# A graph network layer with a mixture of experts: two blocks of programs made one, the first expert's weight splits moved into layer two, table one-hots by broadcast

## The chip, the cores and the metric

One core of a Trainium2 chip. The metric is the device time of one execution in microseconds. Times of the kernel before: 776.9, 775.08 and 777.89 us, median 776.9.

## The reference

```python
def gcn(x, row, col, W, b, n):
    h = x @ W
    deg = segment_sum(ones, col, n)
    dis = where(deg > 0, rsqrt(deg), 0.0)
    return segment_sum(h[row] * (dis[row] * dis[col])[:, None], col, n) + b

x = x + gcn(relu(gcn(layernorm(x), ...W1, b1)), ...W2, b2)       # 1250 x 512, 20000 edges and loops
z = layernorm(x)
val, idx = top_k(z @ router_w.T + router_b, 2)                   # 8 experts
cw = sum over k of softmax(val)[k] * one_hot(idx[k])
h = z @ fc1_w.T + fc1_b                                          # 8 x (2048, 512)
a = silu(h[:1024]) * h[1024:]
out = x + sum over e of cw[e] * (a @ fc2_w[e].T + fc2_b[e])      # 8 x (512, 1024)
```

All arrays are float32.

## The kernel before, in words

**Two blocks.** `graph_block` and `expert_block` each write one program for each of the five engines (PE, ScalarE = ACT, DVE, POOL, SP) into a block of their own. At the end of a block all engines meet; the second block's programs start together. The expert block's buffers are allocated where the graph block's were, so it may write none of them before that meeting. What both use (`raw`, `xg`, `xres`, `tok_i`, `next_i`, `gstart`, PSUM) is allocated outside.

**Graph part.** Edges are counted into a dense matrix by products of one-hots, then both layers are dense products with it. A float32 product with full precision is made of three fast ones: an upper half `hi` (a copy of the value in the format fp32r, made by ACT) and a lower half `lo` (value minus `hi`, made by DVE), multiplied as hi x hi, lo x hi and hi x lo. Layer two (`aggregate2`, L603) has ten rounds m, one for each tile of 128 nodes: PE makes twenty products into one of two banks, DVE adds the result to the residual (`xres`, L1011), takes the layer norm (L805 to L1023, with a root on ACT, L646), SP stores the normed tile to `rows_dram` (L337) and the residual to `out` (L339). PE transposes tile m - 2 (L417), ACT copies it out (L753), PE makes the router's logits of tile m - 3 (L616), and DVE picks the two best of tile m - 4 (`choose`, L991 to L994). Before its round m, PE waits for the residual sum of round m - 2.

**Table.** Behind layer two DVE works out for every node and choice a slot: a tile of 128 rows and a place in it, sorted by expert. For each of 20 (choice, node tile) pairs it makes two one-hots (L1064 `at_place`, 128 x 128; L1065 `in_tile`, 128 x 35, times the node's number), and PE multiplies them into a table of node numbers (L638, 20 products in one bank). DVE turns the table into indices (`next_i` L1073, `tok_i` L1075). POOL gathers the first tile's rows by an indirect DMA (L402) when all rows and routing weights (`cw`, stored by SP at L342 and L344) are in `rows_dram`.

**Expert part.** Eight experts, each a loop over its tiles of 128 gathered rows; 24 tiles in all here. An expert's weights are six chunks of 128 x 2048 (1 MB), four of fc1 and two of fc2; nine places hold chunks in a ring. SP loads chunks, ACT makes the upper halves (`whi`, L1335), DVE the lower halves (`wlo`, L1387), in place of the raw values. The first expert's six chunks are loaded during layer two (L333), but split in the expert block: DVE copies the upper halves 0 and 1 (L1441), ACT makes 2 to 5, and DVE all six lower halves ahead of its first tile. For later experts chunks 0 to 2 are split ahead of the last tiles of the expert before, and DVE makes lower halves 3 to 5 within the first tile, between the steps of that tile. At the block's start SP issues the biases of experts 0 and 1 (L1185, L1188) and chunks 0 to 2 of expert 1 (L1192).

A tile on PE (L1262 transposes, L1282 products, 12 for each chunk): chunks 0 to 3 of fc1, within chunk 3 the transposes of the first half of `a`, chunk 4, the transposes of the second half, those of the next tile's rows, chunk 5. On DVE: the last tile's bias add (L1375), gate 0 (L1393), up 0 and its product with the silu (L1398, L1402), gate 1, the lower half of `a` 0 (L1406), up 1 and its product, lower half of `a` 1, lower half of the next rows (L1368). POOL gathers the rows of the tile after next (L1228) and adds the finished tile to `out` by a scatter DMA (L1221). The order on each engine is written by hand; semaphores carry every dependency.

```python
            for c in range(2):
                chunk_in(v, 0, c)
                v.tensor_copy(chunk(upper(0, c)), loaded(0, c)).then_inc(hi_dve, 1)
            v.wait_ge(x_loaded, 16)
            keep_next_w()
            set_next(2)
            lower_x(1)
            for c in range(CH):
                lower_chunk(0, c)
            for e in range(EX):
                first, last = tiles(v, e)
                tile(e, first, True)
```

Of the kernel before, what the change touches and what calls it, by code (L numbers as in the profile page):

```python
# [63 lines left out]
def build(nc, x, src, dst, W1, b1, W2, b2, rw, rb, wall, fc1b, fc2b, out):  # L64
    rows_dram = nc.dram_tensor("expert_inputs", (N + P, ROW), F32).ap()

    with ExitStack() as ctx:
# [19 lines left out]
        with nc.sbuf_tensor("raw", [P, CH, CW], F32) as raw:  # L87
            pass

# [5 lines left out]
        graph_block(nc, ctx, locals())  # L95
        expert_block(nc, ctx, locals())


def graph_block(nc, outer, env):
    x, src, dst, W1, b1, W2, b2, rw, rb, wall, out = (env[k] for k in (  # L100
        "x", "src", "dst", "W1", "b1", "W2", "b2", "rw", "rb", "wall", "out"))
    ident, xres, raw, tok_i, xg, next_i, gstart, ps = (env[k] for k in (
        "ident", "xres", "raw", "tok_i", "xg", "next_i", "gstart", "ps"))
    raw_in, rows_stored, next_set, x_loaded, out_stored, rows_dram = (env[k] for k in (
        "raw_in", "rows_stored", "next_set", "x_loaded", "out_stored", "rows_dram"))

    with ExitStack() as ctx:
        def sb(name, shape, dt):
            return ctx.enter_context(nc.sbuf_tensor(name, shape, dt))

        def sem(name):
            return ctx.enter_context(nc.semaphore(name))
# [17 lines left out]
        stat_s = at("stat_s", [P, ET, P], BF16, 0)  # L130
        h1hi = at("h1hi", [P, KD, NP], F32R, 0)
        h1lo = at("h1lo", [P, KD, NP], F32R, KD * NP * 4)
        dis_bc = at("dis_bc", [P, NP], F32, 2 * KD * NP * 4)
        sel = at("sel", [DB, 2 * P - DB], F32, 2 * KD * NP * 4 + NP * 4)

        CT = at("CT", [P, NT, NP], F32R, CT_AT)
        CTx = at("CTx", [P, NT, NP], F32, CT_AT)
        early = CT_AT
        hot_dlo = at("hot_dlo", [P, ET, DB], BF16, early)
        early += 64 * -(-ET * DB * 2 // 64)  # L140
        hot_blk = at("hot_blk", [P, ET, ND], BF16, early)
        early += 64 * -(-ET * ND * 2 // 64)
        apart = at("apart", [P, 2, ACT_BATCH, P], FP16, early)
        early += 2 * ACT_BATCH * P * 2
        step4 = 64 * -(-ET * 4 // 64)
        src_i, dst_i, slo_i, shi_i, dlo_i, dhi_i, blk_i = (
            at(n, [P, ET], I32, early + q * step4)
            for q, n in enumerate(("src_i", "dst_i", "slo_i", "shi_i", "dlo_i", "dhi_i", "blk_i")))
        nslo, place_f, dst_f = (at(n, [P, ET], F32, early + q * step4)
                                for q, n in enumerate(("nslo", "place_f", "dst_f"), 7))  # L150
        slo_f, dlo_f, dhi_f = (at(n, [P, ET], FP16, early + q * step4)
                               for q, n in enumerate(("slo_f", "dlo_f", "dhi_f"), 10))

        hhi = at("hhi", [P, NT, D], F32R, H_AT)
        hlo = at("hlo", [P, NT, D], F32R, H_AT + NT * D * 4)

        Wg = at("Wg", [P, KD, D], F32, W_AT)
        Wlo = at("Wlo", [P, KD, D], F32R, W_AT)
        Whi = at("Whi", [P, KD, D], F32R, W_AT + CW * 4)
        xn = at("xn", [P, 2, D], F32, XN_AT)  # L160
        xnT = at("xnT", [P, 2, KD, P], F32, XN_AT + 2 * D * 4)
        h1T = at("h1T", [P, 3, D], F32, XN_AT)

        hot = at("hot", [P, EG, HOTW], BF16, HOT_AT)
        key = at("key", [P, ET], F32, HOT_AT + EG * HOTW * 2)
        iota = at("iota", [P, HOTW], FP16, HOT_AT + EG * HOTW * 2 + step4)
        diag = at("diag", [P, 8, P], F32, HOT_AT)
        xn1 = at("xn1", [P, 4, D], F32, HOT_AT)

        wts = sb("wts", [P, TOP, NT], F32)  # L170
        slot = sb("slot", [P, TOP, NT], I32)
        part_i = sb("part_i", [P, 2, TOP, NT], I32)
        part_f = sb("part_f", [P, 2, TOP, NT], F32)
        token = sb("token", [P, NT], F32)
        iota_g = sb("iota_g", [P, GT], FP16)
        pad_row = sb("pad_row", [P, 1], F32)


        at_place = at("at_place", [P, TOP, NT, P], FP16, CT_AT)
        in_tile = at("in_tile", [P, TOP, NT, GT], FP16, CT_AT + TOP * NT * P * 2)  # L180
        cw = sb("cw", [P, NT, EX], F32)
        pad_at = sb("pad_at", [P, GT], F32)
        b2_bc = sb("b2_bc", [P, D], F32)
        blk_at = sb("blk_at", [P, NB], F32)
        blk_end = sb("blk_end", [P, NB], F32)
        weight = sb("weight", [P, 2, 2], F32)
        ends = sb("ends", [P, 2, 2], F32)
        used = sb("used", [P, 2, 3, NB], F32)
        lim = sb("lim", [2 * NB, 1], F32)
        lim_row = sb("lim_row", [1, 2, NB], F32)  # L190
        degs = sb("degs", [DB, ND], F32)
        eye_b = sb("eye_b", [P, P], BF16)
        zero_b = sb("zero_b", [P, 1], BF16)
# [109 lines left out]
        def all_rows_stored(eng):  # L303
            for i in range(4):
                eng.wait_ge(rows_stored[i], 16 * len(range(i, NT, 4)))
# [1195 lines left out]
```

## Time and profile before

| what | value |
|---|---|
| median of three runs | 776.9 us |
| the profiled execution's own time | 777.02 us |
| its span | 775.2 us |
| granted TensorE clock, mean | 0.961 |
| PE busy | 707.8 us, 91% |
| PEld (weight loads) busy | 542.7 us, 70% |
| DVE busy | 484.8 us, 63% |
| ACT busy | 265.9 us, 34% |
| POOL busy | 102.2 us, 13% |
| DMA moved | 85.66 MB |

One execution, taken by the hardware profiler. Times are us from the start of the span unless marked ns; `L1387` is line 1387 of the kernel before. In a timeline row stand the start, the duration, the engine, the line, the operation, the tile written and those read, and in brackets how long the engine stood idle before it and what ended that. A row with "x6" merges six instructions. The ends of PE's products are modelled. The granted clock is 1.00 at 2.4 GHz and 0.50 at 1.2 GHz.

### The profile page before, as it was taken

The numbers are of one execution on the slowest core, as the hardware profiler recorded it, in microseconds if no ns is written. First come the engines' busy times: TensorE is split into PE (matmuls) and PEld (weight loads), VectorE is DVE, ScalarE is ACT, GpSimd is POOL, SyncE is SP. The second block draws the span as 40 slices with busy tenths as digits, with TensorE's granted clock in tenths as the row PEclk, the third lists the DMA queues.
The fourth block names the chain that finished last, engine by engine and source line by source line (L and its number), as shares of the span: only waits on it lengthen the run. The fifth ranks groups of instructions, "written<-read, shape, count | busy, mean of one in ns | idle before, by whom it ended". The sixth has DMA issues, their size and how long they took to land.

```text
span 775.2 us, 10826 instructions
## 1 busy us (share of the span) xinstructions
PE 707.8 (91%) x3555; PEld 542.7 (70%) x3555; DVE 484.8 (63%) x995; ACT 265.9 (34%) x379; POOL 102.2 (13%) x83
## 2 busy tenths in 40 slices
PE   3876999799999995779999999999999999999993
PEld 1533545488987883567888887788878788888882
DVE  6888779723328668765468468467777785365432
ACT  5574122233420112442144154144555552141121
POOL 3000000000000000222111222122222232111111
PEclk9998999989999996689999999999999999999997
DMA  6000010000008320722291491576675842242111
GB/s 237 2 0 0 1 38 18 2 1 1 1 2 332 142 97 24 276 65 41 54 376 44 117 343 21 192 264 224 225 256 193 294 154 41 49 169 42 27 27 28
DMA packets 22970, 85.66 MB, mean 110 GB/s; under 512 B 4458, under 2 KB 4714, under 8 KB 15760
## 3 DMA queue, kind: packets, MB, share of 16 engines
q1 hardware_dynamic: 17216, 71.62, 24.5%
q0 software_dynamic: 5712, 13.48, 9.0%
q8 instruction: 26, 0.43, 0.2%
q14 instruction: 16, 0.13, 0.0%
HBM read 72.85 MB, written 12.24 MB: 110 GB/s over the span
## 4 chain that ended last, share of the span: by engine, by line
PE 55%; DVE 2%; issue 0%; ACT 0%; DVEq 0%; POOL 0%; POOLq 0%; ACTq 0%
PE ps L1282 51%; PE ps L1262 5%; DVE wlo_a L1387 1%; POOL out L1221 0%; DVE xlo L1368 0%; DVE ysb L1375 0%; ACT xhi L1330 0%; ACT ysb L1326 0%; DVE a L1402 0%; ACT t L1341 0%; DVEq L1457 0%; DVEq L1177 0%; DVEq L1176 0%; DVEq L1373 0%; DVE row_i L1436 0%
## 5 line engine op out<-in xcount | busy, mean ns | idle before, releaser
L1282 PE MATMUL ps<-whi,xlo 128*128 128x512 f32 x384 | 108.6, 405 | 0.0
L1282 PE MATMUL ps<-whi,xhi 128*128 128x512 f32 x384 | 105.6, 397 | 0.7 <-ACT xhi L1330 0.7
L1343 ACT ACTIVATE ahi<-ps 128x512 fp32r<-128x512 f32 x48 | 28.8, 600 | 168.2 <-PE ps L1262 168.2
L1282 PEld LDWEIGHTS ps<-whi,xhi 128*128 128x128 f32 x384 | 72.7, 190 | 18.0 <-ACT xhi L1330 1.1
L1282 PEld LDWEIGHTS ps<-whi,xlo 128*128 128x128 f32 x384 | 71.6, 192 | 15.0
L949 DVE TENSOR_SCALAR hot<-iota,key 128x640 bf16<-128x640 f16 x208 | 66.8, 381 | 16.1 <-PE ps L530 12.0
L1387 DVE TENSOR_TENSOR wlo_a<-raw,whi 128x2048 fp32r<-128x2048 f32 x33 | 74.3, 2285 | 1.5 <-ACT whi L1335 1.4
L1228 POOL DMA_INDIRECT xg<-expert_inputs,next_i x25 | 40.5, 1618 | 260.2 <-DVE next_i L1382 260.2
L1282 PE MATMUL ps<-wlo_a,xhi 128*128 128x512 f32 x256 | 71.2, 400 | 0.0
L530 PE MATMUL ps<-hot,stat_s 128*128 128x320 bf16 x416 | 67.5, 309 | 3.1 <-issue 0.7
L1221 POOL DMA_INDIRECT out<-ysb,row_i x25 | 53.1, 2123 | 97.9 <-ACT ysb L1326 97.9
L1406 DVE TENSOR_TENSOR alo<-ps,ahi 128x512 fp32r<-128x512 f32 x48 | 33.1, 691 | 51.2 <-ACT ahi L1343 51.2
L1282 PE MATMUL ps<-whi,alo 128*128 128x512 f32 x192 | 58.3, 404 | 0.0
L1282 PEld LDWEIGHTS ps<-wlo_a,xhi 128*128 128x128 f32 x256 | 49.4, 193 | 11.8
L1335 ACT ACTIVATE whi<-raw 128x2048 fp32r<-128x2048 f32 x31 | 56.9, 1905 | 0.0
L530 PEld LDWEIGHTS ps<-hot,stat_s 128*128 x416 | 34.8, 100 | 30.3 <-issue 17.5
L1393 DVE TENSOR_TENSOR t<-ps,bias 128x512 f32<-128x512 f32 x48 | 33.0, 688 | 35.2 <-PE ps L1282 35.2
L1282 PE MATMUL ps<-whi,ahi 128*128 128x512 f32 x192 | 55.0, 408 | 0.0
L1398 DVE TENSOR_TENSOR a<-ps,bias 128x512 f32<-128x512 f32 x48 | 33.1, 689 | 33.3 <-PE ps L1282 33.3
L435 PE MATMUL ps<-Wg,xnT 128*128 128x512 f32 x80 | 41.1, 654 | 6.9 <-ACT xnT L662 4.2
L1282 PE MATMUL ps<-wlo_a,ahi 128*128 128x512 f32 x152 | 41.6, 396 | 0.0
L1282 PEld LDWEIGHTS ps<-whi,alo 128*128 128x128 f32 x192 | 36.2, 189 | 7.5
(211 smaller groups left out, 1031.1 us busy)
## 6 DMA issues: line engine op xcount, KB each, us to landing
raw<-in_wall SPq DMA_DIRECT2D x33, 1024.0 KB, 5.9
raw_b<-in_wall SPq DMA_DIRECT2D x15, 1024.0 KB, 6.1
bias<-in_fc1b SPq DMA_DIRECT2D x8, 1024.0 KB, 8.1
xres<-in_x SPq DMA_DIRECT2D x3, 768.0 KB, 6.3
expert_inputs<-xn SPq DMA_DIRECT2D x9, 256.0 KB, 2.3
out<-xres SPq DMA_DIRECT2D x9, 256.0 KB
Wg<-in_W SPq DMA_DIRECT2D x2, 1024.0 KB, 8.0
bias<-in_fc2b SPq DMA_DIRECT2D x8, 256.0 KB, 8.4
```

The costliest lines, as they stand in the source:

```text
L435: return pe.matmul(bank(H_BANKS[t]), xnT[:, t % 2, k, :], Wg[:, k, :], start=(k == 0), stop=(k == KD - 1))
L530: mm = pe.matmul(o[:, 0:HOTW // 2], of_source, hot[:, j, half * HOTW // 2:(half + 1) * HOTW // 2], start=False, stop=False, skip_group_che ...
L949: v.tensor_scalar(hot[:, j, :], iota[:, :], key[:, j:ET][:, bass.ds(i, 1)], float(-HOTW * b), ALU.subtract, ALU.is_equal).then_inc(hot_mad ...
L1221: pool.indirect_dma_start(out, bass.IndirectOffsetOnAxis(row_i[:, :], 0), ysb[:, :], None, compute_op=ALU.add).then_inc(y_added, 16)
L1228: pool.indirect_dma_start(xg[:, :], None, rows_dram, bass.IndirectOffsetOnAxis(next_i[:, :], 0)).then_inc(x_loaded, 16)
L1262: tr = pe.transpose(to[:, k * P:(k + 1) * P], of[:, k * P:(k + 1) * P], ident[:, :])
L1282: mm = pe.matmul(o, l[:, k, :], w(e, c)[:, k, :], start=start and n == 0, stop=stop and n == len(steps) - 1)
L1335: act.activation(chunk(upper(e, c)), loaded(e, c), ACT.Copy).then_inc(hi_act, 1)
L1387: v.tensor_tensor(chunk(lower(e, c)), loaded(e, c), chunk(upper(e, c)), ALU.subtract)\
L1393: v.tensor_tensor(t1[:, q, :], bank(2 * q), bias[:, e % 2, q, 0, :], ALU.add)\
L1398: v.tensor_tensor(a[:, q, :], bank(2 * q + 1), bias[:, e % 2, q, 1, :], ALU.add)\
L1406: v.tensor_tensor(alo[:, q, :, :].rearrange("p k n -> p (k n)"), bank(4 + q), ahi[:, q, :, :].rearrange("p k n -> p (k n)"), ALU.subtract)\
```

## The change

`build` now opens one block; each engine's program of it is the graph part's followed by the expert part's. All buffers have their own place in one plan: the nine places of raw, lower and upper chunks lie in the arena, over `CT` (counts) and `hhi`/`hlo` (layer two's features) where these are done with in time. `t1`, `a`, `alo`, `ysb` and the second biases lie over `xres`. Only the waits written out in the programs are left between the parts.

```diff
+        graph = graph_block(nc, ctx, locals())
+        experts = expert_block(nc, ctx, locals())
+        block = ctx.enter_context(nc.Block())
+
+        @block.vector
+        def _(v):
+            graph["vector"](v)
+            experts["vector"](v)
...
+        def first_upper(act, c):
+            act.wait_ge(raw_in[c], 16)
+            act.activation(whi_flat(c), raw[c][:, :], ACT.Copy).then_inc(hi_act, 1)
+
+        def first_lower(v, c):
+            v.wait_ge(hi_act, c + 1)
+            v.tensor_tensor(wlo_flat(c), raw[c][:, :], whi_flat(c), ALU.subtract).then_inc(lo_dve, 1)
```

ScalarE and DVE in the graph part, layer two's loop over m and what follows it:

```diff
             for m in range(NT):
...
                 if 2 <= m < NT - 1:
                     copy_xn1T(m - 2)
+                if m in (4, 5):
+                    first_upper(act, m - 4)
             copy_xn1T(NT - 2)
             copy_xn1T(NT - 1)
             act.preload_act_table(ACT.Exp)
+            act.wait_ge(agg2_ps, NT)
+            first_upper(act, 2)
             act.wait_ge(var_made, 6 + NT)
             act.activation(mx[:, 1, :], mx[:, 0, :], ACT.Exp).then_inc(root_made, 1)
             act.preload_act_table(ACT.Silu)
+            for c in range(3, CH):
+                first_upper(act, c)
...
                 v.tensor_scalar(xn1[:, m % 4, :], xres[:, m, :], mv[:, m, 0:1], rs[:, m:m + 1],
                                 ALU.subtract, ALU.mult).then_inc(xn_made, 1)
+                if m in (6, 7):
+                    first_lower(v, m - 6)
```

The table, on DVE and PE:

```diff
-            for n in range(TOP * NT):
-                k, t = n // NT, n % NT
-                v.tensor_scalar(at_place[:, k, t, :], iota_p[:, :], part_f[:, 1, k, t:t + 1], None, ALU.is_equal)
-                v.tensor_scalar(in_tile[:, k, t, :], iota_g[:, :], part_f[:, 0, k, t:t + 1], token[:, t:t + 1],
-                                ALU.is_equal, ALU.mult).then_inc(spots_made, 1)
+            over = lambda a, n: a.unsqueeze(2).to_broadcast([P, NT, n])
+            for k in range(TOP):
+                link(v.tensor_tensor(in_tile[:, 0, k, :, :], iota_g[:, :].unsqueeze(1).to_broadcast([P, NT, GT]),
+                                     over(part_f[:, 0, k, :], GT), ALU.is_equal))
+                v.tensor_tensor(in_tile[:, 1, k, :, :], in_tile[:, 0, k, :, :], over(token[:, :], GT), ALU.mult)
+                v.tensor_tensor(at_place[:, k, :, :], iota_p[:, :].unsqueeze(1).to_broadcast([P, NT, P]),
+                                over(part_f[:, 1, k, :], P), ALU.is_equal).then_inc(spots_made, 1)
             v.tensor_scalar(gstart[0:1, 0:EX], base[0:1, :], 1.0 / P, None, ALU.mult)
...
-                pe.wait_ge(spots_made, n + 1)
-                mm = pe.matmul(bank(1)[:, 0:GT], at_place[:, k, t, :], in_tile[:, k, t, :],
+                pe.wait_ge(spots_made, k + 1)
+                mm = pe.matmul(bank(1)[:, 0:GT], at_place[:, k, t, :], in_tile[:, 1, k, t, :],
                                start=(n == 0), stop=(n == TOP * NT - 1))
```

The expert part. On SP, behind the stores of `cw`:

```diff
+            sp.wait_ge(agg2_ps, NT)
             sp.wait_ge(out_stored, 16 * NT)
             load_bias(0)
             load_bias(1)
             for c in range(RING - CH):
                 load_chunk(1, c)
+            sp.wait_ge(table_made, 1)
             for e in range(EX - 1):
```

On POOL; the graph part's gather of the first tile's rows is dropped there:

```diff
-            pool.dma_start(ysb[0:1, :], rows_dram[0:1, 0:D]).then_inc(y_added, 16)
             pool.wait_ge(out_stored, 16 * NT)
+            pool.wait_ge(zero_out, 32)
+            pool.dma_start(ysb[0:1, :], rows_dram[N:N + 1, 0:D]).then_inc(y_added, 16)
+            for i in range(4):
+                pool.wait_ge(rows_stored[i], 16 * len(range(i, NT, 4)))
+            pool.wait_ge(cw_stored, 32)
+            load_x(1)
             pool.wait_ge(xT_ps, 1)
             load_x(2)
```

On DVE and ScalarE:

```diff
-            for c in range(2):
-                chunk_in(v, 0, c)
-                v.tensor_copy(chunk(upper(0, c)), loaded(0, c)).then_inc(hi_dve, 1)
+            first_lower(v, 2)
+            v.wait_ge(out_stored, 16 * NT)
+            v.wait_ge(table_made, 1)
             v.wait_ge(x_loaded, 16)
             keep_next_w()
             set_next(2)
             lower_x(1)
-            for c in range(CH):
-                lower_chunk(0, c)
...
-                late = new and e > 0
-                if late:
+                if new:
                     lower_chunk(e, 3)
                 gate(0)
-                if late:
+                if new:
                     lower_chunk(e, 4)
                 up(0)
...
             copy_x(1)
-            for c in range(2, CH):
-                upper_chunk(0, c)
```

## Rows read from the trace of the kernel before

**Rows 1.** busy us of each engine in four stretches, granted TensorE clock, DMA share, GB/s

```profile
222.00:293.00 71.00, 68.65 (x353) 57.77 (x351) 43.74 (x142) 9.97 (x24) 0.00 (x0) 1.00 0.42 156
317.20:322.30 5.10, 5.05 (x13) 4.00 (x14) 5.07 (x4) 5.10 (x3) 2.97 (x1) 0.53 0.89 280
328.97:333.92 4.95, 0.00 (x1) 0.00 (x0) 4.70 (x6) 1.24 (x2) 0.37 (x1) 0.83 0.55 228
345.07:763.00 417.93, 417.93 (x1932) 336.46 (x1931) 259.70 (x387) 156.63 (x179) 86.16 (x46) 1.00 0.46 146
```

**Rows 2.** the chain of waits, in order of time: start, us, what

```profile
317.92 6.84 DVE wlo_a L1387 x4
...
360.68 12.08 PE ps L1282 x52
378.83 12.09 PE ps L1282 x52
```

**Rows 3.** timeline of PE, DVE and ACT around the first tile's start: start us, us, what

```profile
314.62 1.94 PE L1262 MATMUL ps<-ident,xg 128*128 128x128 f32 x8 [5.29 <-PEq L107]
317.25 2.07 PE L1282 MATMUL ps<-whi,xhi 128*128 128x512 f32 x4 [0.69 <-ACT xhi L1330]
322.28 1.09 PE L1282 MATMUL ps<-whi,xhi 128*128 128x512 f32 x4
...
317.83 13.29 DVE L1387 TENSOR_TENSOR wlo_a<-raw,whi 128x2048 fp32r<-128x2048 f32 x6
...
317.09 7.31 ACT L1335 ACTIVATE whi<-raw 128x2048 fp32r<-128x2048 f32 x4
```

**Rows 4.** timeline of DVE in the table stage

```profile
301.74 0.26 DVE L1064 TENSOR_SCALAR at_place<-iota_p,part_f 128x128 f16<-128x128 f16 x1
302.10 0.25 DVE L1064 TENSOR_SCALAR at_place<-iota_p,part_f 128x128 f16<-128x128 f16 x1
...
309.65 0.16 DVE L1073 SCALAR_TENSOR_TENSOR next_i<-ps,pad_at 128x1 int32<-128x1 f32 x1
```

**Rows 5.** DVE groups by shape, 0 to 125 us: busy us, mean ns

```profile
L949 DVE TENSOR_SCALAR hot<-iota,key 128x640 bf16<-128x640 f16 x138 | 44.4, 381 | 13.9 <-PE ps L530 10.9 <-PEq L503 0.8 <-issue 0.6
L810 DVE TENSOR_TENSOR hot_blk<-iota,dhi_f 128x3200 bf16<-128x3200 f16 x2 | 7.0, 3478 | 0.0
L810 DVE TENSOR_TENSOR hot_dlo<-iota,dlo_f 128x2560 bf16<-128x2560 f16 x2 | 5.6, 2812 | 0.0
```

**Rows 6.** weight loads: nine in a row (timeline); the table's (L638, ns min/median/max)

```profile
298.64 0.46 PEld L631 LDWEIGHTS ps<-mem_b,ones_b 128*128 128x128 bf16 x9
...
L638 PEld LDWEIGHTS ps<-in_tile,at_place x20: 102/104/106, 302.2 to 309.1; 128*128 128x128 f16 x20
```

**Rows 7.** timeline of POOL: the gathers of the first and second tile's rows

```profile
310.73 1.16 POOL L402 DMA_INDIRECT xg<-expert_inputs,next_i  x1 [301.73 <-DVE next_i L1073]
...
318.05 2.97 POOL L1228 DMA_INDIRECT xg<-expert_inputs,next_i  x1 [2.09 <-DVE next_i L1382]
```

**Rows 8.** us to landing of the gathers issued at 310.73, 318.05 and 545.12

```profile
xg<-expert_inputs,next_i POOLq DMA_INDIRECT x1, 3.5
xg<-expert_inputs,next_i POOLq DMA_INDIRECT x1, 8.9
xg<-expert_inputs,next_i POOLq DMA_INDIRECT x1, 8.5
```

**Rows 9.** SP's last store; all transfers 314 to 332; the hardware queue 314 to 345

```profile
300.59 0.58 SPq L344 DMA_DIRECT2D expert_inputs<-cw  x1
...
314.00:332.00 18.00, 13.66 (x48) 10.62 (x48) 17.28 (x13) 7.98 (x6) 3.98 (x4) 0.78 0.88 335
...
q1 hardware_dynamic: 1008, 5.77, 48.7%
```

**Rows 10.** timeline of DVE in layer two: two residual sums

```profile
277.95 0.75 DVE L1011 SCALAR_TENSOR_TENSOR xres<-ps,dis,xres 128x512 f32<-128x512 f32 x1 [1.61 <-PE ps L603]
...
283.86 0.75 DVE L1011 SCALAR_TENSOR_TENSOR xres<-ps,dis,xres 128x512 f32<-128x512 f32 x1 [1.62 <-PE ps L603]
```

More of the change, by code:

```diff
@@ L94, in build @@
         out_stored = sem("out_stored")
[L95 to L112, printed above, removed]
+        agg2_ps = sem("agg2_ps")
+        table_made = sem("table_made")
+        hi_act = sem("hi_act")
+        lo_dve = sem("lo_dve")
+        cw_stored = sem("cw_stored")
+        zero_out = sem("zero_out")
         CT_AT = CH * CW * 4
@@ L139, in graph_block @@
[L139 to L148, printed above, removed]
@@ L292, in graph_block @@
-        bank = lambda i: ps[:, i, :]
-        flat = ps[:, :, :].rearrange("p b n -> p (b n)")
-        def block_bounds(engine, b):
-            _, v = nc.values_load_multi_w_load_instructions(
-                rng_i[0:1, b:b + 4, :].rearrange("p b q -> p (b q)"), engines=[engine], min_val=0, max_val=LAST,
-                bass_reorder=False,
-                skip_runtime_bounds_check_because="no edge lies in a group from LAST on")
-            return [(nc.s_assert_within(v[2 * q], 0, LAST - 1, skip_runtime_bounds_check_because="under the end"),
-                     v[2 * q + 1]) for q in range(4)]
@@ L405, in _ @@
+            experts["gpsimd"](pool)
         @block.tensor
         def _(pe):
[L408 to L418 removed]
@@ new lines, in aggregate1 @@
+                    if n >= 2:
+                        pe.wait_ge(agg1_scaled, n - 1)
+                    for i in range(2 * NT):
+                        k, part = i % NT, (hhi, hlo)[i // NT]
+                        if n == 0:
+                            pe.wait_ge((hhi_made, hlo_made)[i // NT], k + 1)
+                        mm = pe.matmul(bank(3 + n % 2)[:, 0:hi - lo], view(part[:, k, j * P:(j + 1) * P]),
+                                       counts[:, k, lo:hi], start=(i == 0), stop=(i == 2 * NT - 1))
@@ new lines, in _ @@
+        either(large, aggregate2)
+        pe.wait_ge(mem_made, 1)
+        mem = mem_b[:, :, :].rearrange("p t e -> p (t e)")
+        for t in range(NT):
+            mm = pe.matmul(bank(5)[:, 0:EX], ones_b[:, :], mem_b[:, t, :], start=(t == 0),
+                           stop=(t == NT - 1))
+        mm.then_inc(sums_ps, 1)
+        pe.matmul(bank(2)[:, 0:NT * EX], below[:, :], mem, start=True, stop=False, skip_group_check=True)
+        for s in range(1, NT):
+            mm = pe.matmul(bank(2)[:, s * EX:NT * EX], ones_b[:, :], mem[:, 0:(NT - s) * EX],
+                           start=False, stop=(s == NT - 1), skip_group_check=True)
@@ new lines, in expert_block, with loaded, upper, lower @@
+    alo_made = sem("alo_made")
+    y_ps = sem("y_ps")
+    y_sum = sem("y_sum")
+    y_out = sem("y_out")
+    w_kept = sem("w_kept")
+    y_added = sem("y_added")
+    rows_set = sem("rows_set")
+    tick = sem("tick")
+    XT, Y = 6, 7
+    bank = lambda i: ps[:, i, :]
+    place = lambda e, c: (CH * e + c) % RING
+    slots_in = raw_in + raw_b_in
+    def loaded(e, c):
+        return raw[place(e, c)][:, :]
+    def upper(e, c):
+        return whi[place(e, c)]
+    def lower(e, c):
+        return wlo[place(e, c)]
@@ L1462 @@
+    return parts
 def kernel(**inputs):
```

2214 lines of the change are left out of this document (1110 added, 1104 removed).

## The prediction

> **What bounds the kernel now.** I read the busy times by stretch first [rows 1]. In the 418 us from 345.07 us to 763 us PE is busy throughout at a granted clock of 1.00, and in layer two (222 to 293) it is busy 68.65 of 71 us. What is left lies between, 293 to 345 us, where PE waits or is cold: a granted clock of 0.53 (the 1.2 GHz level) as the first tile's products begin, and not one busy moment from 328.97 to 333.92. The change acts there alone, so the prediction is a new timetable of those 52 us. The chain of waits then names what holds PE in that stretch, the weight subtraction on DVE (L1387), and gives the rhythm of a later tile: 18.15 us from the first product at 360.68 to the next tile's at 378.83 [rows 2]. The timeline gives the first tile [rows 3]: transposes from 314.62, products from 317.25 on to 345.07, so 27.8 us, 9.7 more than the rhythm. All six lower halves come on DVE, 13.29 us in a row, ahead of the bias adds that free PE; and PE is cold at the start and, after the stop, again.
>
> **The forecast's sum** is made against the profiled execution, 777.02 us with a span of 775.2; that lies 0.1 us over the median of the three runs, 776.9.
>
> **Table one-hots.** Twenty pairs of instructions start 0.36 us apart, 7.2 us from 301.74 on [rows 4]. In their place stand, for each of the two choices, two broadcast operations on 350 elements and one on 1,280. The nearest rows are the broadcast compares of the degree part: 3,478 ns for 3,200 elements and 2,812 for 2,560, so 1.04 ns an element and 0.15 us fixed [rows 5]. That makes 0.51 + 0.51 + 1.48 = 2.50 us, 5.0 for both and 5.1 with two links: 2.1 less. But nine more table products now follow the last one-hot: nine weight loads in a row took 0.46 us, and 104 ns each where they stand alone [rows 6], so 0.46 to 0.94, taken as 0.6, nearer to the nine in a row. **-1.5 us**, bounds -1.7 and -1.2. One rule speaks against this edit: the Trainium skill, VectorE: DVE Perf Modes, "Why `tensor_tensor` can't do 2×_2P or 4×", says that an operation with two tensors can't use the modes that a tensor_scalar can. By rate alone 2,560 places at 1.04 ns against 0.26 ns (from 0.25 us for 128 elements and 381 ns for 640 [rows 4, 5]) would cost 2.0 us more. The trace agrees on the rates, but the fixed share of 40 instructions is larger than that.
>
> **The block boundary.** PE resumes at 314.62 after 5.29 us for which the trace names the boundary's line (L107) [rows 3], and the gather of the first rows had landed at 310.73 + 3.5 = 314.23 [rows 7, 8]. In one block nothing waits but for the data: **-0.3 us**, bounds 0 and -0.4. The end of the run has its boundary as before.
>
> **What is moved ahead of the gather.** In the old kernel SP issues four bias loads and three chunks, 5.77 MB, from the boundary at 314.6 on, and they keep the DMA engines at a share of 0.88 up to 332 [rows 9], 17.4 us from the first issue. Now SP goes on right behind the weights' stores, at 300.59 + 0.58 = 301.2. The load thus runs until about 318.6, and the first gather falls into it. Its index is ready 1.5 us earlier than now (309.65 + 0.16), at 308.3, and POOL starts 0.9 us later as now (309.81 to 310.73 [rows 4, 7]), at 309.2. Just then DVE runs the new lower half of chunk 2 (2.28 us, from 308.4 to 310.7). The gather at 318.05 met the same subtraction, begun at 317.83, and took 2.97 us on POOL, to 0.9 us past the end of that chunk; the one before took 1.16 [rows 3, 7]. So the issue ends at 311.6. From there that gather needed 8.9 - 2.97 = 5.9 us under the load, the slowest of the later ones, issued at 545.12 beside chunk loads, 8.5 - 1.16 = 7.3, and the quiet first one 3.5 - 1.16 = 2.3 [rows 7, 8]. I take 5.9, the row with the same transfers beside it: landing at 317.5, so 8.3 us after POOL's start instead of 3.5: **+4.8 us**. Bounds: 0 (quiet) and +6.5 (7.3 with a POOL delay of 2.7).
>
> **The first tile.** ScalarE splits upper halves 0 and 1 in rounds four and five of layer two and 2 to 5 during the table; DVE makes lower halves 0 and 1 in rounds six and seven, 2 behind the table and 3 to 5 within the tile. ScalarE's six times 1.83 us (7.31 for four [rows 3]) lie in idle time: it is busy 10 of the 71 us of layer two [rows 1]. Chunk 2 stands ahead of the exponential and may move it by 0.2 us, while DVE waits for PE's column sums at that place; cost 0. In layer two DVE is idle 1.61 us before each residual sum, for PE [rows 10]. Two insertions of 2.28 us make two sums late, by 0.7 and 1.4 us. PE asks only for the sum two rounds back, so nothing waits: cost 0, and 1.4 us without that cover. Now the tile, counted from its first product T: twelve products at half clock until T + 5.0 (317.25 to 322.28), then at full clock 2.8 us for twelve [rows 3]; DVE's operations on 512 elements I take at 0.7 us each (0.75 with three operands [rows 10]). Lower half of the rows to T + 0.7, bias add and chunk 3 to T + 3.7; the gate waits for the first chunk's products, T + 5.0, and ends at T + 5.7; chunk 4 to T + 8.0, up and the product with the silu to T + 9.4. PE has 28 more products of 0.233 us before it turns that result, so it arrives at T + 11.5. Four transposes (0.5 us: eight cold ones took 1.94) and eight products more end chunk 3 at T + 13.9; up and its product on DVE end at T + 15.3, and PE, with seven products of chunk 4, arrives at T + 15.5. So there is no stop and no second cold stretch: 18.15 + (5.03 - 2.80) = 20.4 us, against 27.8: **-7.4 us**. Bounds -8.0 (the clock comes back at once) and -5.4, since the margin of 0.2 us, and a like one for the last lower half of `a` behind chunk 5, can each be missed by 1 us.
>
> **Sum.** -1.5 - 0.3 + 4.8 - 7.4 = -4.4 us: the transposes start at 317.5 instead of 314.6, the first tile is over at 340.6 instead of 345.07, and nothing behind it changes. 777.0 - 4.4 = 772.6 us.
>
> **Rivals.** (1) *The gather only shares with the load, packet by packet.* It has 128 rows, 8 for each of 16 DMA engines; the load's 1,008 packets took 48.7% of 16 engines in 31 us, 0.24 us each [rows 9]. Eight exchanges cost 1.9 us, the landing is at 311.6 + 2.3 + 1.9 = 315.8, and the time is 777.0 - 6.1 = 770.9; wholly quiet it is 769.0. The loaded gathers in rows 8, 3.6 and 5.2 us late instead of 1.9, speak against it. The Trainium skill, DMA: Bandwidth & Descriptors, "Queues, rings and completion order", has each DMA engine take turns between its queues at whole packets. That rule would favour this case; the trace bears it out only in that no gather waits for all of a load. (2) *The gather waits for the whole load*, to 318.6, and lands half to all of the quiet 2.3 us later, at 320: -1.9 us, 775.1, no difference. For it speaks that the gather at 318.05 was 3.6 us late, against it that it landed at 327.0 with the load still running. (3) *Layer two stalls, slower.* If a lower half in rounds six and seven holds PE, as when a bank or a normed tile comes late, the price is the delay, 1.4 us, as long as the clock stays, as it does in layer two with its 2.35 idle us (1.00 [rows 1]). After a stop as long as that before 333.92 it halves, and two rounds of 5.9 us (277.95 to the next sum [rows 10]) take 11.8 each: up to +11.8, with -4.4 a time of 784.4. It turns the sign once over 4.4 us are lost. Against it: PE's wait is two rounds deep. That the first tile is not held by the splits, so that moving them does nothing, is excluded by the chain [rows 2].
>
> **How the numbers follow.** A measurement of this kernel can tell 0.3%, 2.3 us, from no change: faster is below 774.6. The forecast has 0.65, of which 0.60 is faster and 0.05 same (its bad bounds: +6.5 for the gather with -7.4 gives 774.3; with -5.4 for the tile 776.3). Rival 1 has 0.20, faster. Rival 2 has 0.10, 0.02 faster and 0.08 same. Rival 3 has 0.05, slower. So faster 0.82, same 0.13, slower 0.05. The range reaches from 768.0, below the quiet gather with the table's best bound, to 775.6, past rival 2; outside lie rival 3, the doubly bad forecast and the sum of all best bounds (-1.7 - 0.4 - 8.0: 766.9).
>
> **What would show it.** Right: six broadcast operations on DVE of 5.1 us in all; the gather on POOL with about 2.4 us and over 7 us to landing; chunk loads beside it; PE from 317.5, twelve cold products and no stop in the first tile; the rhythm of 18.15 us from then on. Wrong: transposes before 315.5 (rival 1) or after 319.5 (rival 2); PE idle or a clock under 1.00 in rounds seven to nine (rival 3); a wait of PE in the first tile for DVE's product; a load of an activation table more than now; or a longer rhythm of the later tiles, which I exclude because their instructions are the same.

## The result and the profile after

The changed kernel takes 767.74 us (median of 7 runs, 765.26 to 770.91), the kernel before 775.08 us in runs beside it (7 runs, 773.42 to 777.89): a ratio of 0.990, 95% interval 0.988 to 0.992. The forecast was 772.6 us, its range ended at 768.0. The direction was right and the time lies just under the range. The gain is 7.3 us by the medians and 8.1 us by the two profiled executions, where 4.4 was forecast. The forecast started from 777.02 us, and the kernel before came out 1.9 us below that over its seven runs. The profiled execution took 768.93 us with a span of 767.2, so 8.1 us less than the profiled one of before.

Busy time of each engine in three stretches of the changed kernel, in the columns of [rows 1]:

```profile
222.00:293.00 71.00, 71.00 (x364) 59.67 (x362) 47.71 (x139) 13.81 (x27) 0.00 (x0) 1.00 0.41 156
322.60:340.25 17.65, 17.65 (x81) 14.29 (x79) 13.19 (x18) 5.63 (x8) 1.89 (x1) 0.95 0.14 23
340.25:755.42 415.17, 414.68 (x1933) 335.63 (x1931) 259.71 (x387) 156.58 (x179) 86.32 (x47) 1.00 0.46 147
```

Layer two has PE busy all 71 us, the two added subtractions included, and the rest of the first tile has no stop. The third line is the first to read closely. It runs from the second tile's first product to the end of the last tile's products, 23 tiles, as the fourth of [rows 1] does, and it is 415.2 us long instead of 418.4 (345.07 to 763.44). That stretch was to stay as it was.

Timeline of PE, changed kernel: the table's products, the first tile, the second tile's first product, and four fc1 products in a later tile:

```profile
307.28 0.48 PE L683 MATMUL ps<-in_tile,at_place 128*128 128x35 f16 x10 [1.92 <-DVE at_place L1120]
317.54 1.97 PE L1317 MATMUL ps<-ident,xg 128*128 128x128 f32 x8 [9.78 <-DMA xg<-expert_inputs,next_i]
320.26 2.07 PE L1337 MATMUL ps<-whi,xhi 128*128 128x512 f32 x4 [0.75 <-ACT xhi L1386]
...
325.02 1.07 PE L1337 MATMUL ps<-whi,xhi 128*128 128x512 f32 x4
...
340.25 1.09 PE L1337 MATMUL ps<-whi,xhi 128*128 128x512 f32 x4
...
399.85 1.07 PE L1337 MATMUL ps<-whi,xhi 128*128 128x512 f32 x4
400.75 1.07 PE L1337 MATMUL ps<-whi,xlo 128*128 128x512 f32 x4
```

What released the transposes is now the gather's DMA, no longer the block's boundary (L107 in [rows 3]). They start at 317.54, forecast 317.5, and the next tile at 340.25, forecast 340.6. The last two rows start 0.90 us apart; in the kernel before four such products are 0.93 us apart:

```profile
418.70 1.08 PE L1282 MATMUL ps<-whi,xlo 128*128 128x512 f32 x4
419.62 1.10 PE L1282 MATMUL ps<-wlo_b,xhi 128*128 128x512 f32 x4
420.56 1.08 PE L1282 MATMUL ps<-whi,xhi 128*128 128x512 f32 x4
```

Timeline of DVE, changed kernel: layer two, the exponential's consumer, the table, chunk 2, and the product that chunk 3 waits for:

```profile
276.80 2.28 DVE L139 TENSOR_TENSOR wlo<-raw,whi 128x2048 fp32r<-128x2048 f32 x1
...
285.94 0.73 DVE L1062 SCALAR_TENSOR_TENSOR xres<-ps,dis,xres 128x512 f32<-128x512 f32 x1
...
290.86 0.75 DVE L1062 SCALAR_TENSOR_TENSOR xres<-ps,dis,xres 128x512 f32<-128x512 f32 x1 [0.64 <-PE ps L648]
...
299.29 0.17 DVE L1091 TENSOR_SCALAR mx<-mx 128x10 f32<-128x10 f32 x1 [0.84 <-ACT mx L816]
...
302.35 0.52 DVE L1117 TENSOR_TENSOR in_tile<-iota_g,part_f 128x350 f16<-128x350 f16 x1
302.90 0.52 DVE L1119 TENSOR_TENSOR in_tile<-in_tile,token 128x350 f16<-128x350 f16 x1
303.35 1.48 DVE L1120 TENSOR_TENSOR at_place<-iota_p,part_f 128x1280 f16<-128x1280 f16 x1
...
308.09 0.16 DVE L1129 SCALAR_TENSOR_TENSOR next_i<-ps,pad_at 128x1 int32<-128x1 f32 x1
...
308.39 2.29 DVE L139 TENSOR_TENSOR wlo<-raw,whi 128x2048 fp32r<-128x2048 f32 x1
...
328.75 0.69 DVE L1457 TENSOR_TENSOR a<-a,t 128x512 f32<-128x512 f32 x1
```

The timelines of ACT, of POOL and of SP, and POOL's gather with its us to landing:

```profile
297.25 1.91 ACT L135 ACTIVATE whi<-raw 128x2048 fp32r<-128x2048 f32 x1
299.06 0.19 ACT L816 ACTIVATE mx<-mx 128x10 f32<-128x10 f32 x1
...
309.28 2.32 POOL L1277 DMA_INDIRECT xg<-expert_inputs,next_i  x1 [10.13 <-issue]
...
301.90 0.36 SPq L1231 DMA_DIRECT2D bias<-in_fc1b  x1
...
303.81 1.43 SPq L1238 DMA_DIRECT2D raw<-in_wall  x3
```

```profile
xg<-expert_inputs,next_i POOLq DMA_INDIRECT x1, 8.2
```

The two profiles laid side by side, step by step (us; starts of the rows named, and in the last column what the forecast had):

```
step                                          before          after           difference  forecast
start to the last residual sum                289.76          290.86          +1.1        0
last sum to the first one-hot                 11.98           11.49           -0.5        0
first one-hot to next_i                       7.91            5.74            -2.2        -1.5
next_i to POOL's start                        1.08            1.19            +0.1        0
POOL's start to landing                       3.5             8.2             +4.7        +4.8
landing to the transposes                     0.39            0.06            -0.3        -0.3
transposes to the first product T             2.63            2.72            +0.1        0
T to the second tile's first product          27.82           19.99           -7.8        -7.4
sum, to the second tile                       345.07          340.25          -4.8        -4.4
second tile to the end of the last products   418.4           415.2           -3.2        0
```

With 0.1 us in the tail these are the 8.1 us between the profiles; the ratio's interval allows 6.4 to 9.4. The first two steps scatter from one execution to the next and are not the change's: in the profiles of all fourteen kernels of this case the last residual sum comes at 286.4 to 290.9 us, and the next step takes 11.1 to 13.0.

### The profile page after: what moved, and what is told of

Read it like the earlier page. It is cut to its first block, busy times and chain, and to the rows that moved or that the text cites. A ratio compares the mean times of both kernels' runs of the same rounds, so it can differ in the third digit from the quotient of the medians.

```text
span 767.2 us, 10781 instructions
## 1 busy us (share of the span) xinstructions
PE 699.3 (91%) x3555; PEld 538.0 (70%) x3555; DVE 480.1 (63%) x959; ACT 269.7 (35%) x381; POOL 101.3 (13%) x83
## 4 chain that ended last, share of the span: by engine, by line
PE 79%; DVE 9%; ACT 5%; issue 4%; DMA 1%; DVEq 0%; POOL 0%; ACTq 0%; SPq 0%; POOLq 0%
PE ps L1337 41%; PE ps L575 8%; PE ps L613 6%; PE ps L648 6%; PE ps L480 6%; PE ps L1317 5%; DVE wlo L1442 5%; PE ps L633 4%; ACT whi L1391 2%; PE ps L462 1%; DMA xg<-expert_inputs,next_i 1%; DVE ysb L1430 1%; DVE a L1457 1%; ACT xnT L707 1%; ACT apart L697 1%
## 5 line engine op out<-in xcount | busy, mean ns | idle before, releaser
L1337 PE MATMUL ps<-whi,xlo 128*128 128x512 f32 x384 | 106.2, 398 | 0.0
L1442 DVE TENSOR_TENSOR wlo<-raw,whi 128x2048 fp32r<-128x2048 f32 x45 | 101.6, 2285 | 2.8 <-ACT whi L1391 2.8
L1337 PE MATMUL ps<-wlo,xhi 128*128 128x512 f32 x384 | 103.3, 391 | 0.0
L1337 PEld LDWEIGHTS ps<-wlo,xhi 128*128 128x128 f32 x384 | 72.4, 189 | 15.6
L1391 ACT ACTIVATE whi<-raw 128x2048 fp32r<-128x2048 f32 x42 | 77.2, 1906 | 0.0
L575 PEld LDWEIGHTS ps<-hot,stat_s 128*128 x416 | 34.6, 100 | 30.5 <-issue 18.2
L1337 PE MATMUL ps<-wlo,ahi 128*128 128x512 f32 x192 | 52.4, 394 | 0.0
L480 PE MATMUL ps<-Wg,xnT 128*128 128x512 f32 x80 | 43.7, 690 | 6.9 <-ACT xnT L707 4.2
## 6 DMA issues: line engine op xcount, KB each, us to landing
xres<-in_x SPq DMA_DIRECT2D x3, 768.0 KB, 6.4
```

The costliest lines, as they stand in the source:

```text
L480: return pe.matmul(bank(H_BANKS[t]), xnT[:, t % 2, k, :], Wg[:, k, :], start=(k == 0), stop=(k == KD - 1))
L575: mm = pe.matmul(o[:, 0:HOTW // 2], of_source, hot[:, j, half * HOTW // 2:(half + 1) * HOTW // 2], start=False, stop=False, skip_group_che ...
L1337: mm = pe.matmul(o, l[:, k, :], w(e, c)[:, k, :], start=start and n == 0, stop=stop and n == len(steps) - 1)
L1391: act.activation(whi_flat(place(e, c)), loaded(e, c), ACT.Copy).then_inc(hi_act, 1)
L1442: v.tensor_tensor(wlo_flat(place(e, c)), loaded(e, c), whi_flat(place(e, c)), ALU.subtract)\
```

## The experiments

Each kernel was run beside the kernel before on its chip (medians there 774.3, 775.54 and 775.08 us). Four questions stood: why the later tiles are shorter, what the load costs the gather, whether the splits carry the gain, and what the table gives.

### Where the 3.2 us come from: the later tiles

The instructions of a later tile are the same, and so is what they wait for. What differs is where the buffers lie. By the order of the allocations, in bytes of a partition, the kernel before has `whi` at 113,632 and `xhi` at 203,872: 90,240 apart, which is 352 times 256 and 128 over. In the one plan of the changed kernel that distance is a multiple of 2,048. The first theory was absolute alignment (a start at a multiple of 64), the second the distance.

**off32**, the whole arena 32 bytes further:

```diff
-        start = 64 * -(-nc.sbuf_base // 64)
+        start = 64 * -(-nc.sbuf_base // 64) + 32
```

> The changed kernel with its whole arena moved by 32 bytes (weights, upper and lower halves, rows); the instructions and their order stay. Theory (the first expert's tile accounts for 4.8 us of the gain, and 3.2 us come from the later tiles because the stationary and moving operands of the products now start at multiples of 64 bytes): products of fc1 go back from 0.907 to 0.93 us for four, the rhythm of a tile from about 18.0 to 18.15 us, and the time rises by about 3 us over the changed kernel, to 4.5 to 5 us under the kernel before. Rival (the rhythm has to do with the order of programs or with chance of a run): the rhythm stays at 18.0.

Measured: 766.21 us (765.72 to 769.43), ratio 0.990 (0.988 to 0.993), plain later tiles 17.96 us. Nothing was lost, so the absolute alignment theory fell.

**before64**, the kernel before with all of these buffers at multiples of 64, their distance kept:

```diff
+        sb("pad", [P, 8], F32)
         with nc.sbuf_tensor("raw", [P, CH, CW], F32) as raw:
```

> The kernel before with 32 unused bytes ahead of raw, so that all buffers of the expert part start at multiples of 64 bytes; two blocks, order and instructions stay. Address theory: rhythm 18.0 us or less (fc2's operands are aligned as well, so perhaps 17.9), 3 to 5 us faster than the kernel before. Rival (one block of programs makes the later tiles faster): rhythm 18.15, no change.

Measured: 775.45 us (773.38 to 778.26), ratio 1.0015 (0.9998 to 1.0031), plain tiles 18.19 us. Nothing was gained: the same verdict from the other side.

**x32**, **x128**, **x256**, **x1024**, in the changed kernel the activations alone moved, by so many bytes:

```diff
-    xhi = at("xhi", [P, KD, P], F32R, XN_AT)
-    xlo = at("xlo", [P, KD, P], F32R, XN_AT + D * 4)
+    xhi = at("xhi", [P, KD, P], F32R, XN_AT + 32)
+    xlo = at("xlo", [P, KD, P], F32R, XN_AT + D * 4 + 32)
```

> The changed kernel with only xhi and xlo moved by 32 bytes (the stationary operands of fc1); the weights stay at multiples of 64. Theory A (a stationary operand off 64 bytes slows its products): four products of fc1 take 0.93 us again, fc2 stays at 0.93, rhythm 18.15. Theory B (the moving operand's address matters): fc1 stays at 0.907.

> The changed kernel with xhi and xlo moved by 128 bytes against the weights. If the phase counts modulo 128 or less, fc1 stays at 0.907 us for four products; if modulo 256 or more, 0.93 and a rhythm of 18.2. The kernel before had this very distance (90,240 = 44 x 2048 + 128) and 0.93, so 0.93 is expected.

> The changed kernel with xhi and xlo moved by 256 bytes against the weights. A distance of 128 bytes modulo 2048 cost the gain (18.19 us), 1,024 kept it (18.04). If the phase counts modulo 256: 0.907 us for four products of fc1 and 18.03; if modulo 512 or 1024: 0.93 and 18.2.

> The changed kernel with xhi and xlo moved by 1,024 bytes against the weights. Phase modulo 1024 or less: 0.907 for four products and 18.03; modulo 2048: 0.93 and 18.2. Either result narrows the modulus; I lean to a smaller one (256 or 512), so to 0.907.

**before_phase**, the kernel before with `xhi`, `xlo`, `ahi` and `alo` moved by 1,920 bytes, so that their distance to the weights becomes a multiple of 2,048:

```diff
+        sb("pad", [P, 480], F32)
         xhi = sb("xhi", [P, KD, P], F32R)
```

> The kernel before with 1,920 unused bytes ahead of xhi, so that xhi, xlo, ahi and alo (loaded as stationary operands) lie at the weights' halves plus whole multiples of 2048 bytes; nothing else is changed. The absolute alignment theory fell (the changed kernel moved by 32 bytes as a whole kept 18.03 us a tile; xhi and xlo moved alone lost it, 18.21). Relative theory (a product is faster when its stationary and its moving operand lie at the same address modulo some power of two, up to 2048): all 72 products of a tile take 0.227 us instead of 0.233, a rhythm of 17.8 us and 7 to 9 us less than the kernel before. Rival (only the changed kernel's plan or program has this gain): 18.2, no change.

The measured rhythm (from one start of POOL's gathers to the next, 23 in all; "plain" is the usual one of 16 of them; the other seven, the first tiles of the later experts, take 18.2 us in every kernel, but for one in before, before64 and before_phase, whose gather started 0.35 us late, so that it reads 17.9 and its neighbour that much more):

```
kernel        (xhi - whi) mod 256   plain tile   mean of all    time, us
before        128                   18.16        18.18          775.08
before64      128                   18.19        18.20          775.45
x128          128                   18.17        18.19          770.39 (one run)
x32           32                    18.19        18.21          768.81 (one run)
changed       0                     17.96        18.04          767.74
off32         0                     17.96        18.03          766.21
x256          0                     17.97        18.04          768.72 (one run)
x1024         0                     17.97        18.04          767.56 (one run)
before_phase  0 (and ahi, alo)      17.89        17.99          770.27
```

PE's timeline of x128, then of before_phase: the products of fc1 in the same stretch, 0.93 and 0.91 us from one four to the next:

```profile
398.31 1.08 PE L1337 MATMUL ps<-whi,xhi 128*128 128x512 f32 x4
399.24 1.10 PE L1337 MATMUL ps<-whi,xlo 128*128 128x512 f32 x4
```

```profile
398.83 1.07 PE L1283 MATMUL ps<-whi,xhi 128*128 128x512 f32 x4
399.74 1.07 PE L1283 MATMUL ps<-whi,xlo 128*128 128x512 f32 x4
```

So the rate follows the distance between the buffer that PE loads as weights here (`xhi`, `xlo`) and the one that it streams (`whi`, `wlo`): 0.233 us a product out of phase, 0.227 in phase. The edits move `xhi` and `xlo` against everything else in the arena at once; that it is the streamed operand that counts is the nearest reading, not shown by itself. Moves of 256 and 1,024 bytes keep the phase and the short tile, 32 and 128 lose both. The single runs' times scatter as much as the effect (x32 and x256 are equal), their tiles do not. before_phase gains 0.6% (ratio 0.994, 0.992 to 0.997) with nothing of the change in it, 16 plain tiles by 0.27 us being 4.3 us. I had expected 7 to 9, for all tiles and for fc2 as much as for fc1: fc2 in phase gives 0.07 us a tile where 0.15 was expected, and seven tiles gain nothing. In the changed kernel `ahi` and `alo` are still 160 and 192 over, and fc2's fours stay 0.93 apart.

Why the seven tiles gain nothing, PE's and DVE's timelines of the changed kernel show, in the first of them and in the plain tile after it:

```profile
348.43 1.07 PE L1337 MATMUL ps<-whi,xhi 128*128 128x512 f32 x4
349.56 0.66 PE L1317 MATMUL ps<-ident,a 128*128 128x128 f32 x4
...
366.66 1.07 PE L1337 MATMUL ps<-whi,xhi 128*128 128x512 f32 x4
367.57 0.60 PE L1317 MATMUL ps<-ident,a 128*128 128x128 f32 x4
...
348.81 0.69 DVE L1457 TENSOR_TENSOR a<-a,t 128x512 f32<-128x512 f32 x1 [0.24 <-ACT t L1397]
```

In the plain tile the transposes of `a` start 0.91 us behind the four products ahead of them, in the other 1.13 us, just behind DVE's product, which ends at 349.50. DVE makes three lower halves (6.7 us) at the start of such a tile, so its product is ready 9.3 us into the tile in phase or out of it. Out of phase PE comes there at that very time (9.3 us in the kernel before too); in phase it would come at 9.1 and waits.

### What the load costs the gather: late

```diff
             load_bias(0)
+            sp.wait_ge(x_loaded, 16)
             load_bias(1)
             for c in range(RING - CH):
```

> The changed kernel, in which SP waits for the first gathered rows before it issues the second bias and the three chunks of expert 1; the first bias stays ahead. Theory of the prediction (the load holds the first gather up by 3.6 to 4.8 us): the gather lands some 5 us after POOL's start, POOL delayed by DVE's chunk still, transposes from about 314, and 3 to 4 us less than the changed kernel, so 11 us under the kernel before. Rival (the gather is slow for another reason, POOL's delay or the stores of the routing weights): no change, or under 1 us.

Measured: 763.48 us (762.02 to 766.33), ratio 0.987 (0.984 to 0.989). The timeline of POOL and of PE, and the gather's us to landing:

```profile
305.41 2.32 POOL L1278 DMA_INDIRECT xg<-expert_inputs,next_i  x1 [10.69 <-issue]
...
310.16 1.97 PE L1318 MATMUL ps<-ident,xg 128*128 128x128 f32 x8 [6.27 <-DMA xg<-expert_inputs,next_i]
```

```profile
xg<-expert_inputs,next_i POOLq DMA_INDIRECT x1, 4.7
```

From POOL's start to the transposes it is 4.75 us instead of 8.26. The load beside it cost 3.5 us, and POOL's slower issue, which stays, the other 1.2. The kernel is 4.3 us faster than the changed one by medians (of two chips). The chunks are not missed later: the second tile takes as long, 18.21 us.

### Do the splits carry the gain: nosplit

The changed kernel, with DVE's six lower halves back where they stood (ACT's upper halves stay moved):

```diff
-                if m in (6, 7):
-                    first_lower(v, m - 6)
...
             lower_x(1)
+            for c in range(CH):
+                first_lower(v, c)
...
-                if new:
+                if new and e > 0:
                     lower_chunk(e, 3)
```

> The changed kernel in which DVE makes all six lower halves of the first expert behind the lower half of the first rows, as in the kernel before; ScalarE's upper halves, one block, the table and the addresses stay. Theory (the moved splits are worth 7.4 us of first tile): the first tile takes 27 to 28 us again, PE stops for 5 us and is cold after it; POOL's gather is issued 1.3 us sooner, so 6 to 7 us slower than the changed kernel, about 773 to 774. Rival (the gain of the tile comes from elsewhere, as the loads lying earlier): under 2 us slower.

Measured: 774.69 us (771.72 to 777.34), ratio 0.999 (0.997 to 1.001). The timelines of DVE, PE and POOL:

```profile
316.62 13.29 DVE L139 TENSOR_TENSOR wlo<-raw,whi 128x2048 fp32r<-128x2048 f32 x6
...
332.70 1.12 PE L1315 MATMUL ps<-ident,a 128*128 128x128 f32 x4 [5.92 <-DVE a L1455]
333.47 2.06 PE L1335 MATMUL ps<-whi,xlo 128*128 128x512 f32 x4
...
305.90 1.06 POOL L1275 DMA_INDIRECT xg<-expert_inputs,next_i  x1 [10.76 <-issue]
```

The stop of 5.9 us is back, and behind it four products take 2.06 us at a granted clock of 0.50 (1.2 GHz). The first tile takes 27.1 us (316.04 to 343.17). Without the splits the change gains nothing that the runs can tell: the gather behind the load (3.9 us) costs most of what table, boundary and tile rhythm give (2.2, 0.3 and 3.2). The issue on POOL, with no subtraction beside it, took 1.06 us.

### The table alone: oldtab

The changed kernel with the twenty pairs of one-hots, PE following each:

```diff
+        for n in range(TOP * NT):
+            k, t = n // NT, n % NT
+            v.tensor_scalar(at_place[:, k, t, :], iota_p[:, :], part_f[:, 1, k, t:t + 1], None, ALU.is_equal)
+            v.tensor_scalar(in_tile[:, 1, k, t, :], iota_g[:, :], part_f[:, 0, k, t:t + 1], token[:, t:t + 1],
+                            ALU.is_equal, ALU.mult).then_inc(spots_made, 1)
```

> The changed kernel with the twenty pairs of one-hots on scalars instead of the broadcasts. From the start of the one-hots to next_i: 7.9 us as in the kernel before, where the changed kernel has 5.74 (the prediction had 6.4). Rival (the broadcasts win through the place of the buffers): under 7.

Measured: 771.66 us in one run, and 7.91 us from the first one-hot (301.98) to `next_i` (309.89), to the digit the value of before. By broadcast it is 5.74.

### Toward a faster version: best, best2

**best** joins late, the phase of `ahi` and `alo`, and ACT's chunk 2 behind the exponential, and lets DVE's chunk 2 wait until POOL has issued the gather:

```diff
-    ahi = sb("ahi", [P, 2, KD, P], F32R)
+    ahi = at("ahi", [P, 2, KD, P], F32R, XN_AT + 2 * D * 4)
...
-    alo = stored("alo", [P, 2, KD, P], F32R, 7 * D * 4)
+    alo = stored("alo", [P, 2, KD, P], F32R, 320)
...
             load_x(1)
+            pool.sem_inc(gathered, 1)
...
+            v.wait_ge(gathered, 1)
             first_lower(v, 2)
```

> The changed kernel with four edits: SP's load behind the first gather, as in the run late; ahi and alo in the same phase as the weights; the upper half of chunk 2 behind the exponential; DVE's lower half of chunk 2 only after POOL has issued the gather. By the theories: -3.6 us (late) - 24 x 0.15 = -3.6 (fc2's products) - 0.5 (exponential) - 1.3 (POOL's delay): 9 us under the changed kernel, about 758 us. If the relative theory is wrong for fc2, 762.

Measured: 764.01 us (761.61 to 765.94), ratio 0.985 (0.983 to 0.987), a miss by 6 us. The term for fc2's products failed as in before_phase: the 16 plain tiles take 17.90 us instead of 17.96, 1.0 us in all for 3.6. The term for POOL's delay failed too, and DVE's and POOL's timelines show how:

```profile
306.65 2.29 DVE L139 TENSOR_TENSOR wlo<-raw,whi 128x2048 fp32r<-128x2048 f32 x1 [0.80 <-DVE tok_i L1130]
...
306.79 3.08 POOL L1278 DMA_INDIRECT xg<-expert_inputs,next_i  x1 [10.18 <-issue]
```

The increment fired before the issue's work was done, so the subtraction began 0.14 us ahead of it, and the issue took 3.08 us; the gather landed after 5.5 us, 0.8 later than in late and not 1.3 sooner. **best2** drops that wait and puts the subtraction behind the gather's landing:

```diff
             set_next(2)
+            first_lower(v, 2)
             lower_x(1)
```

> As the run best, but DVE makes the lower half of chunk 2 behind the index of the second tile, in the 2.39 us in which it waits for the upper half of the rows; there POOL has long issued the first gather. In best the wait on POOL's count let DVE go before the gather was issued, and both ran at once (3.08 us on POOL). Theory (a subtraction of two SBUF operands on DVE holds up POOL's gather): POOL takes 1.0 us instead of 3.08, the gather lands 1.3 us sooner than in late, and the first tile keeps its 20 us: 761 to 762 us, 13 to 14 under the kernel before. Rival (POOL's time isn't on the path, or the subtraction delays the first products): no gain over late.

Measured: 760.08 us (759.75 to 763.04), ratio 0.982 (0.979 to 0.985): 15.0 us under the kernel before and 7.7 under the changed one. POOL's and PE's timelines, and the landing:

```profile
305.39 1.06 POOL L1277 DMA_INDIRECT xg<-expert_inputs,next_i  x1 [10.16 <-issue]
...
308.80 1.97 PE L1317 MATMUL ps<-ident,xg 128*128 128x128 f32 x8 [4.93 <-DMA xg<-expert_inputs,next_i]
```

```profile
xg<-expert_inputs,next_i POOLq DMA_INDIRECT x1, 3.4
```

The gather is as quick as the quiet one of before, and the second tile starts at 331.83.

## Why the prediction was right or wrong

**The step that failed** is the last one in the list of what would show it wrong: "a longer rhythm of the later tiles, which I exclude because their instructions are the same". A shorter one was not considered at all, and the sum had "nothing behind it changes". The instructions are the same, their addresses are not: the change makes one memory plan, and 23 tiles lie behind it. The step was worth -3.2 us in the profiles, and without it the time would lie inside the range (767.74 + 3.2 = 770.9). That the time fell outside by 0.3 us is in part chance: the kernel before came out at 775.08 us where the forecast started from 777.02, and those 1.9 us would have sufficed as well. The gain of 7.3 us for 4.4 is no chance: the interval allows 6.4 to 9.4. The diff showed that `xhi` and the chunks got new places. What it would do no row of before could say, but it was an unknown that belonged in the range, with either sign.

**Two bounds were drawn too tight**, by the prediction's own terms. The gather's bound of 0 gives 777.0 - 1.5 - 0.3 - 7.4 = 767.8 us by itself, already below the range's end of 768.0. And if the clock came back at once, the first tile would take the rhythm's 18.15 us, 9.7 less than 27.8, not 8.0.

**The new timetable** held: transposes at 317.54 for 317.5, second tile at 340.25 for 340.6. That close a match is luck: the graph part took 1.1 us more up to the last sum, the table and the first tile gave 1.1 us more than forecast, and 0.5 us came between. In off32, with the same programs, the transposes start at 314.79. The 1.1 us have two parts of opposite sign. Two early groups of products took 6.64 and 5.13 us instead of 5.43 and 3.70 (+2.65); the second ran at a granted clock of 0.72, and the first reads 1.00 in both kernels. And the kernel before stops PE for 1.58 us at the entry to layer two, as before64 does; before_phase stops 0.23 us there and the changed kernel not at all. Neither belongs to the change: the first group takes 5.36 to 6.64 us in the kernels that have the changed graph part, and oldtab, one of them, has a stop of 1.31 us. What sets them is open.

**The table** gave 2.2 us, not 1.5. DVE's operations took 0.52, 0.52 and 1.48 us, as worked out from the degree part's; but the next operation started before the end of the one before (1.40 us behind the start of one that takes 1.48), so the six took 4.8 us for 5.1, and the ten products behind the last one-hot took 0.48 us, where I had 0.6 for nine of them beside what followed the old one-hots anyway. oldtab shows the whole difference, 7.91 to 5.74. That the operation on two tensors is slower by the element, as the prediction had it (1.04 ns against 0.26), did not decide here.

**The exponential** was not free. DVE's next use of `mx` came 1.53 us behind its making instead of 0.60, [0.84 <-ACT]; the cover, PE's column sums, hid half, and about 0.5 us are left in this profile (from `mx` to the reciprocal 1.74 instead of 1.28). In the profiles of the other kernels with this order on ACT that distance is 0.6 to 1.5 (0.6 in late, nosplit, oldtab, x256 and x1024), so it is a race near a tie.

**The gather** took 8.2 us for 8.3, 2.32 on POOL for 2.4. The reasons hold too: late takes the load away and gets 3.5 us, best2 takes the subtraction away as well and gets back to 3.4 us in all, and nosplit, with the load alone beside it, has 7.4. Those do not add up exactly (1.06 and 6.3 us under the load in nosplit, 2.32 and 5.9 in the changed kernel). *Rival 1*, taking turns by packet, would have made it 1.9 us; the load cost 3.5 to 4. That is refuted as a price of 0.24 us for each of eight turns; whether the queues take longer turns is not shown. *Rival 2* is refuted as well: the gather landed at 317.5 in the changed kernel and at 313.3 in nosplit, and in the microsecond after each the transfers still ran at a share of 0.95 or more (0.97 in the changed kernel), as the windows of nosplit show:

```profile
313.00:314.00 1.00, 0.68 (x3) 0.68 (x4) 0.23 (x2) 0.00 (x0) 0.00 (x0) 0.50 0.95 401
314.00:315.00 1.00, 1.00 (x7) 0.89 (x5) 0.00 (x0) 0.00 (x0) 0.00 (x0) 0.50 1.00 426
```

The load ended 2.4 us behind the gather's landing there (at 315.7) and 1.4 us in the changed kernel (at 318.9, the gather's at 317.5). These are small margins, and whether a longer load would hold the gather longer was not tried; in the kernel before it landed at 327.0 with the load running on to 332. The Trainium skill, SBUF — State Buffer, "Who interferes with whom", says that a DVE instruction with two SBUF inputs contends with a GpSimd instruction that reads SBUF. The trace agrees: an issue takes 0.96 to 1.16 us alone, 2.32 with a subtraction begun 0.9 us before it, 3.08 with one begun at the same time.

**The first tile** took 19.99 us for 20.4. Chunk 3's half of `a` was ready at 329.4 (328.75 + 0.69), T + 9.2 for T + 9.4, and PE turned it at T + 11.1 without a wait. Of the 0.4 us, some 0.2 are the new rate of 36 fc1 products at full clock, and the rest the twelve at the low clock, which took 4.76 us for 5.0. How long the low clock lasts differs from one execution to the next: the tile takes 19.5 us in off32 and 20.9 in best, so the match to 0.4 us is partly luck, the missing stop is not. nosplit shows that DVE's splits alone make the 7 us.

**Layer two** lost nothing: from its first aggregate product to the last sum it takes 54.5 us for 54.3 before, and the sums came late about as forecast: the one at 285.94 has no wait and is 1.0 us late for 1.4, and the next, at 290.86, waits 0.64 us for PE again. *Rival 3* did not occur.

## What to carry to other kernels

A change that moves buffers can change the rate of every product that reads them: before calling a stretch unchanged, compare the distances between operands modulo 256 bytes, and read the step between equal products in both traces. Move work into the idle time of an engine only after looking at what else starts there: the split beside the gather's issue and the load ahead of it gave back 5 of the 13 us that the change won (2.2, 0.3, 7.8 and 3.2 against 4.7 and the exponential's 0.5). A single wait on SP and one line moved on DVE took the gather's share back (8.2 us to 3.4).

## What the runs showed that I had not expected

- **PE's rate depends on the distance of its two operands.** A 128x512 product takes 0.227 us with the distance a multiple of 256 bytes and 0.233 with 32 or 128 over; moving both together by 32 bytes changes nothing. The Trainium skill, SBUF — State Buffer, "Who interferes with whom", gives PE two read ports that are independent of each other, one for the weights and one for the moving operand. The measurement differs by 2.6% of a product, and it decides. What in the chip does this was not found, other distances than these were not tried, and why fc2, brought into phase too, gives only 0.07 us a tile stays open.
- **A faster engine gains only where no other is about to set the pace.** In the first tile of each later expert DVE's product was ready just when PE came for it, so those seven tiles kept their 18.2 us when PE's products became faster.
- **A semaphore raised behind an indirect DMA on POOL does not say that the issue is done**: in best it let DVE start 0.14 us ahead of the 3.08 us that the profile shows as the issue (spans on POOL are rough).
